# Spreading expert weights over partitions: two pairs' rows per transfer instead of one

### What does this kernel compute?

```python
x = _layernorm(x + attention(x))
w_dense = zeros((T, 64)).at[arange(T)[:, None], tidx].add(tw)   # 8 weights a token, 0 elsewhere
def body(acc, ws):
    wg, wu, wdn, cw = ws                       # cw: one weight per token for this expert
    hmid = silu(x @ wg) * (x @ wu)             # F = 64 hidden values
    return (acc + cw[:, None] * (hmid @ wdn), None)
y, _ = scan(body, zeros_like(x), (We_gate, We_up, We_down, w_dense.T))
x = _layernorm(x + y + shared)
```

### What was edited?

Two neighbouring pairs are loaded together. The rows are stored in the scratch so that the rows of one side of all pairs (k = 0 or 1) follow each other; one transfer then takes two rows, 4,096 bytes to a partition, into two neighbouring slots, and two transfers (one for each half of the partitions) serve two pairs. Both pairs share one semaphore, and both slots must be free before the transfers are issued. The loads of weight groups that were behind pairs 12, 16 and 18 stay there.

```diff
         def spread_landed(q):
-            return sem[f"spread_in{spread_slot(q)}"], 32 * ((q - KEPT - 1) // SPREADS + 1)
+            return sem[f"spread_in{spread_slot(q) // 2}"], 32 * ((q - KEPT - 1) // SPREADS + 1)
...
-            def load_spread(q):
+            def load_two_spreads(q):
                 if q > KEPT + SPREADS:
-                    sp.wait_ge(*spread_free(q - SPREADS))
+                    for n in (q, q + 1):
+                        sp.wait_ge(*spread_free(n - SPREADS))
+                to = w_spread[:, spread_slot(q):spread_slot(q) + 2, :].rearrange("p n s -> p (n s)")
                 for k in range(2):
-                    sp.dma_start(w_spread[k * F:(k + 1) * F, spread_slot(q), :],
-                                 w_scratch[2 * (q - 1) + k:2 * (q - 1) + k + 1, :].to_broadcast([F, HALF])).then_inc(spread_landed(q)[0], 16)
+                    sp.dma_start(to[k * F:(k + 1) * F, :], by_side[k:k + 1, (q - 1) * HALF:(q + 1) * HALF].to_broadcast([F, 2 * HALF])).then_inc(spread_landed(q)[0], 16)
...
-            sp.dma_start(w_scratch, w_rows[:, :]).then_inc(sem["rows_out"], 16)
+            by_side = w_scratch.rearrange("(k n) s -> k (n s)", k=2)
+            sp.dma_start(w_scratch.rearrange("(k n) s -> n k s", k=2), w_rows[:, :]).then_inc(sem["rows_out"], 16)
             sp.wait_ge(sem["rows_out"], 16)
-            for q in range(KEPT + 1, PAIRS + 1):
-                load_spread(q)
-                if q in LOADS_BEHIND:
-                    load_group(RAW + LOADS_BEHIND.index(q))
+            for q in range(KEPT + 1, PAIRS, 2):
+                load_two_spreads(q)
+                if q + 1 in LOADS_BEHIND:
+                    load_group(RAW + LOADS_BEHIND.index(q + 1))
```

### Where does the old version spend its time?

One profiled execution on the slowest core, in us unless ns is written; L12 is line 12 of the kernel. 1 busy time (PEld: TensorE's weight loads), 2 busy tenths in 40 slices (PEclk: granted clock), 3 DMA queues, 4 the chain that ended last, 5 costly groups with the idle time before them and its releaser, 6 DMA issues.

```text
span 109.1 us, 1726 instructions; the slowest of 8 cores (107.8 to 109.1 us)
## 1 busy us (share of the span) xinstructions
PE 102.2 (94%) x515; PEld 83.0 (76%) x516; DVE 84.3 (77%) x228; ACT 73.7 (68%) x134; POOL 67.6 (62%) x53
## 2 busy tenths in 40 slices
PE   5999999999989989999998999999999999999940
PEld 2697889998869858876676878888888888888840
DVE  1357889765789888989859994979676678999681
ACT  5168799999326998989547996675954562454631
POOL 0042992069990024899599999998999996600000
PEclk9999999999999999999999999999999999999999
DMA  3999999940000000027977999999976623000002
GB/s 77 181 279 290 308 304 356 313 182 3 0 3 6 0 0 0 0 48 109 241 197 192 238 258 233 250 241 276 212 181 171 147 74 127 0 0 0 0 0 96
DMA packets 7737, 15.25 MB, mean 140 GB/s; under 512 B 1264, under 2 KB 1648, under 8 KB 7728
## 3 DMA queue, kind: packets, MB, share of 16 engines
q1 hardware_dynamic: 7728, 15.15, 52.6%
HBM read 14.75 MB, written 0.39 MB: 139 GB/s over the span
## 4 chain that ended last, share of the span: by engine, by line
PE 67%; DVE 7%; POOL 7%; DMA 6%; ACT 6%; issue 3%; SPq 2%; DVEq 0%; POOLq 0%
PE ps L232 19%; PE ps L234 18%; PE ps L233 18%; DMA w_spread<-w_scratch 4%; POOL w_lo L875 3%; PE ps L477 3%; PE ps L415 3%; PE ps L487 2%; DMA w_scratch<-w_rows 2%; ACT gated L799 2%; POOL act_g L922 2%; PE ps L408 2%; SPq L383 2%; ACT gated L699 1%; POOL rstd L879 1%
## 5 line engine op out<-in xcount | busy, mean ns | idle before, releaser
L699 ACT ACTIVATE hid_hi<-ps 128x512 fp32r<-128x512 f32 (+2 forms) x36 | 21.0, 586 | 11.1 <-DVE ps L1189 5.5
L922 POOL TENSOR_TENSOR act_g<-act_g,w_spread 128x512 f32<-128x512 f32 x20 | 25.8, 1319 | 2.6 <-DMA w_spread<-w_scratch 2.6
L875 POOL TENSOR_TENSOR w_lo<-w_raw,shared_room 128x768 fp32r<-128x768 f32 x12 | 22.3, 1860 | 7.6 <-DVE masked L1103 7.6
L234 PE MATMUL ps<-x1T_hi,w_lo 128*128 128x512 f32 (+1 forms) x70 | 26.3, 376 | 0.0
L799 ACT ACTIVATE act_g<-ps 128x512 f32<-128x512 f32 x28 | 16.6, 601 | 8.9 <-PE ps L234 7.7
L1198 DVE TENSOR_TENSOR hid_lo<-ps,hid_hi 128x512 fp32r<-128x512 f32 x31 | 21.2, 685 | 0.4 <-ACT hid_hi L699 0.3
L232 PE MATMUL ps<-x1T_hi,shared_room 128*128 128x512 f32 (+1 forms) x49 | 19.2, 393 | 0.5 <-DVE hid_lo L1198 0.5
L233 PE MATMUL ps<-x1T_lo,shared_room 128*128 128x512 f32 (+1 forms) x49 | 19.1, 390 | 0.0
L1189 DVE TENSOR_TENSOR ps<-act_g,ps 128x512 f32<-128x512 f32 x19 | 13.2, 692 | 5.7 <-POOL act_g L922 2.9
L234 PEld LDWEIGHTS ps<-x1T_hi,w_lo 128*128 128x128 f32 x70 | 13.1, 188 | 2.6
L234 PE MATMUL ps<-hid_hi,w_lo 128*128 128x512 f32 x31 | 12.2, 393 | 0.0
(11 more groups left out here) (187 smaller groups left out, 216.8 us busy)
## 6 DMA issues: line engine op xcount, KB each, us to landing
w_spread<-w_scratch SPq DMA_DIRECT2D x56, 128.0 KB, 4.3
w_raw<-w_pairs SPq DMA_DIRECT2D x16, 384.0 KB, 10.3
x_tok<-x SPq DMA_DIRECT2D x2, 256.0 KB, 4.2
then<-then_in SPq DMA_DIRECT2D x1, 384.0 KB, 6.4
out<-x_tok SPq DMA_DIRECT2D x2, 128.0 KB, 1.7
first<-first_in SPq DMA_DIRECT2D x1, 194.0 KB, 3.0
w_scratch<-w_rows SPq DMA_DIRECT2D x1, 128.0 KB, 2.3
```

Source lines behind the costliest of these rows:

```text
L234: return nc.tensor.matmul(to, lhs[1], rhs[0], start=False, stop=stop)
L699: return nc.scalar.activation(to, of, ACT.Copy, **more)
L875: return nc.gpsimd.tensor_tensor(to, a, hi.bitcast(F32), ALU.subtract)
L922: nc.gpsimd.tensor_tensor(silu_of(q), silu_of(q), w_spread[:, spread_slot(q), :], ALU.mult).then_inc(sem["weighted_sb"], 1)
```

### How fast was the old version?

| what | measured |
|---|---|
| time, median of 3 runs | 111.48 us (110.36 to 111.99) |
| time of the profiled execution | 110.86 us |
| its span on the slowest core | 109.1 us (107.8 to 109.1 over the cores) |
| TensorE matmul busy | 102.2 us, 94% of the span |
| VectorE, ScalarE, GpSimd busy | 84.3, 73.7, 67.6 us |
| spread transfers | 56 of 128 KB, median 4.3 us from issue to landing |

### What happened to the run time?

The kernel now needs 1.7% more time.

The kernel after takes 114.33 us (median of 4 runs, 112.13 to 115.66) against 111.07 us for the kernel before (median of 4, 110.36 to 111.99); the ratio is 1.0173, with an interval of 1.0109 to 1.0236. It is slower, by 1.1 to 2.4%. The ratio leaves out the two executions of the kernel after that lie more than 1.5% above its fastest (115.38 us, the profiled one, and 115.66 us), and on the chip of the first four experiments some cores were granted a clock of 0.83 in every profile and the kernel before took 119.65 us, so of those only cores above 0.95 are read.

The account below looks back on a forecast made before the run. TensorE was taken to bound the kernel, with only the start mattering: pair 5 late, +0.8 us, less a vanished stall, -0.5 us, gave +0.3 us on 111.48 us. Predicted 111.5 us, range 110.2 to 112.6 us.

Parts of the forecast that it names:

- The sum behind the forecast: TensorE's two early waits: +0.8 us for late pair 5, -0.5 us for earlier pair 6, +0.3 us in all.
- two matmuls: TensorE's matmuls at 53.61 us and 57.86 us, the only waits the spreads can touch; 0.49 us at the latter.
- only the start matters for TensorE: From 57.86 us TensorE waits for nothing more until the tail, except 2.2 us in all for weight loads.
- the 28 spared issues save nothing: On the transfer queue, halving the issues, 0.60 us each, saves nothing as such after 58 us.
- pair 5 would be late: VectorE gets pair 5 at 52.9 us, not 52.11 us; TensorE's wait at 53.61 us grows by about 0.8 us.
- The second transfer was to take about 4.6 us: Issued at 48.27 us, carrying pairs 5 and 6, it lands at 52.9 us, half a microsecond past 4.18 us.
- The gain of 0.5 us: GpSimd starts pair 6 about 0.9 us earlier, so TensorE's 0.49 us stall at 57.86 us can vanish.
- Later spreads have several microseconds of lead: Transfers after the start are loaded several microseconds before need, and TensorE is not waiting there.
- The slow case that was named: Doubled transfers land in double the time, at 56.6 us; pair 5 comes 4.5 us late; kernel about 115.5 us.

Follow-up runs that it names:

- the first four experiments: Against the change: first turn undoubled, 121.0 us; only first turn doubled, 121.62; doubled in old layout, 121.09; nothing issued behind first two transfers, 125.44; kernel before 119.65.

### Why was the prediction wrong?

The forecast was 111.5 us, no change that shows, in a range of 110.2 to 112.6 us. The kernel takes 114.33 us; by the ratio of 1.0173 it is 113.0 us, above the range as well. The sum behind the forecast was +0.3 us, so its sign was right, but it was taken for nothing, and by the ratio +1.9 us was measured.

**The main cause.** The routing weights of the expert pairs 5 to 32 are read from a scratch in DRAM, and those of pairs 5 to 8, the first that come this way, land later. TensorE, which never idled more than 0.5 us there, idles for 1.2 to 3.4 us between 53 and 61 us (mean of eight cores 1.91 us against 0.09 us). Two parts of the change bring this about, and either is enough. With the doubled transfers alone, in the old layout of the scratch, the kernel took 115.05 us against 112.09 us and TensorE idled 1.91 us on average. With the new layout alone and the 56 old transfers it took 114.72 us against 111.48 us (1.0206 to 1.0343) and TensorE idled 1.93 us. The two costs don't add up: together they cost no more than either. The whole idle time stands at the same two matmuls in all three kernels, but the parts share it out differently: the change puts 1.46 us at the first and 0.45 us at the second, the doubled transfers alone 0.84 and 1.07 us, the layout alone 0.44 and 1.49 us.

**What held.** That only the start matters for TensorE is what the trace after shows: no core waits 0.15 us or more from 61 to 100 us. That the 28 spared issues save nothing fits this. That pair 5 would be late, and hold VectorE and through it the rest of pair 4 (the low half of its hidden values, for which TensorE waits), was the right mechanism, on all eight cores. The forecast named two matmuls at which these transfers can hold TensorE, and it stalls at just these.

**Pair 5's lateness was mis-sized: 0.8 us was put down, 1.43 us was measured (VectorE's wait, mean of eight cores; TensorE's stall behind it is 1.46 us).** The second transfer was to take about 4.6 us, worked out from the 4.18 us of the fourth transfer on one core plus half a microsecond for the doubled bytes, for which no row was given. The second transfer of before took only 2.9 to 3.4 us; doubled, it takes 4.8 to 5.8 us. On a chip where the kernel before took 119.65 us, it took 4.3 to 4.6 us on cores at full clock when nothing was issued behind it, and 4.4 to 4.6 us with doubled transfers behind it, so its own size accounts for the lateness there. Why it took up to 1.2 us more in the change is open.

**The gain of 0.5 us wasn't there.** With its two doubled transfers, pair 6 was to come 0.9 us earlier, and a stall of 0.49 us at the second matmul was to vanish. It comes at 53.4 us on average instead of 52.7 us: the same 512 KB had to land either way, and now the DMA engines, busy all the time from 52 to 58 us (share 0.95 to 1.06 over the cores, 0.66 to 0.86 before), set when. Besides, the stall stood in the one core read, with 0.2 us on one more and nothing on the other six: 0.09 us on average, which grew to 0.45 us.

**"Later spreads have several microseconds of lead" was wrong for pairs 7 and 8.** Doubled transfers are issued every 0.63 us and land every 1.17 us on core 0, so each comes later after its issue than the last. Pair 7 is complete at 56.1 us on average instead of 54.0 us, GpSimd waits up to 3.12 us for it, and on six cores TensorE stalls at the second matmul, 0.15 to 2.05 us. This term was missing from the sum. Even before, GpSimd waited for such transfers three times behind 70 us on the core read, up to 0.94 us, so not every later pair had that lead. The slow case that was named, landing in double the time and 115.5 us, lies close to the measured time by luck: pair 7 on the worst core landed 8.19 us after its issue, but pair 5, on which that case rests, came 1.43 us late and not 4.5 us.

**The new layout was taken to be free.** The sum had no term for it. By itself it costs a factor of 1.0274, and with a distance of 74 KB instead of 64 KB between the two sides still 1.0206. Which property of the order slows the reads is open.

**The later pairs** are not free either: with the old layout, the start kept as before and only pairs 13 to 32 doubled, the kernel took 113.94 us against 111.48 us (1.0135 to 1.0276), with up to 1.73 us of idle TensorE behind 70 us on one core. The change shows none of this; that its late start hides it is argued, not shown.

By the Trainium skill, page "DMA: Bandwidth & Descriptors", section "Bandwidth", transfers are best batched to 1 MiB or more, its table giving 138 GB/s for 64 KB and 341 GB/s for 1 MB. By that rule the change would have been a gain. The traces here show none at these sizes: from 52 to 58 us core 0 moved 236 GB/s instead of 209 GB/s, but with a busy share of the DMA engines of 1.06 instead of 0.80, so less per busy time, and what TensorE needed was the first 256 KB early.

### What carries over to other kernels?

Where the first of a row of transfers is awaited, its own size decides when the work behind it starts. Doubling only the later ones cost some 2% here as well, so measure their lead first. An issue interval that leaves the DMA engines partly idle (busy 0.66 to 0.86 here) is a pacing that keeps the landings in order of need; before putting more bytes into it, compare the bytes per issue interval (208 GB/s here before, twice that after) with the GB/s of a full stretch (some 224 GB/s). When a batch needs another layout in DRAM, time the layout by itself, with the old transfers.

### What did the runs show of the hardware that was not expected?

Reads of one row to 64 partitions cost different DMA time by where the rows lie: with the new layout and the old transfers, 2,048-byte rows read alternately from two places 64 KB apart kept the engines 0.95 busy for 166 GB/s on one core and 0.69 busy for 193 GB/s on another of the same run (52 to 58 us). Cores 2 and 3, and 6 and 7, were slow together there, with 2.7 to 3.5 us of idle TensorE. The Trainium skill, page "HBM Reference", section "Specifications (TRN2)", says that two cores share the bandwidth of one memory domain, about 358 GB/s for each. On the two cores read, no stretch of 2 us from 52 to 58 us moved more than 238 GB/s, so that share is not what was reached. No run here shows whether the neighbours disturb each other.

The granted clock of TensorE fell on one core after the two stalls. Core 6 of the kernel after, which had idled 1.37 and then 2.05 us, against core 2, which had idled 1.63 and 0.41 us and kept its clock (the last three columns are the granted clock, the DMA engines' busy share and GB/s; core 6 first):

```profile
62.00:64.00 2.00, 2.00 (x7) 1.52 (x6) 2.00 (x5) 1.89 (x4) 2.00 (x3) 0.50 0.70 124
64.00:66.00 2.00, 2.00 (x8) 1.59 (x7) 1.69 (x3) 2.00 (x4) 2.00 (x2) 0.70 0.84 176
...
62.00:64.00 2.00, 2.00 (x10) 1.59 (x9) 2.00 (x5) 2.00 (x5) 2.00 (x2) 1.00 1.02 225
64.00:66.00 2.00, 2.00 (x10) 1.61 (x9) 1.97 (x4) 2.00 (x5) 2.00 (x3) 1.00 1.00 121
```

At 0.50, which is 1.2 of 2.4 GHz, a matmul starts every 0.43 us instead of every 0.23 us; eight such steps between 61.84 and 65.25 us cost some 1.6 us on top of the stalls. This core had the longest span, 113.6 us; less its 3.42 us of idle time and these 1.6 us it lies at 108.6 us, among the other cores. With the layout alone the same showed on core 6, which idled 0.92 and 2.60 us and was granted 0.50 from 62 to 64 us. Core 7 of that run idled almost as long, 0.91 and 2.25 us, and was granted 1.00 from 60 to 68 us.
